# Listed edges by their column number: one look-up instead of two, and new orders of loads, sums and work

### Which function is being tuned?

```python
# layer 0: e = A = adj; ssp(x) = softplus(x) - log 2
g = exp(coeff * (e[:, :, :, None] - offsets) ** 2)       # 64 Gaussians of each edge
h = ssp(einsum('bijg,fg->bijf', g, W1) + b1)
Wf = einsum('bijf,gf->bijg', h, W2) + b2
rf = einsum('bjd,fd->bjf', r, Wa)                        # r = x
y = einsum('bjf,bijf->bif', rf, Wf * A * A)
y = einsum('bid,ed->bie', ssp(einsum('bif,df->bid', y, Wd1) + bd1), Wd2) + bd2
x = layernorm(x + y)
# layer 1
adj = adj + I;  d = adj.sum(axis=2) ** -0.5
x = layernorm(x + einsum('bnm,bme->bne', d[:, :, None] * adj * d[:, None, :], x @ weight) + bias)
```

### Which lines change?

Each listed edge now carries its column number. `max_index` on VectorE gives the place of each of the 16 ranks, and the 13 for the lists are kept in `rows`, beside the values, a base and now the projected features, in the place of the adjacency row. So one look-up of 155 columns (13 values, base, 13 columns, 128 features) takes the place of one with 142 and another with 128, and `list_features` with its copies is gone. The one-hot matrix of a listed edge compares the numbers 0 to 127 with the column instead of an adjacency row with the value. `match_replace` stands in for the masked product behind the first eight ranks. The loads of weights go out on the queue of SyncE, in another order and cut otherwise; the adjacency of the first four graphs comes in two halves. The sum that guards the exponential comes from ScalarE's accumulator in place of GpSimd additions; GpSimd's sums of adjacency and identity stand after other work; a flag for equal values in one column is new. The orders of all engines and the banks that hold each result are new.

```diff
+BASE = RANKS
+COLUMN = BASE + 1
+FEATURE = COLUMN + REST
+ROW = FEATURE + P
...
-WARM = 6
+WARM = 5
...
-FIRST_SUM = [(1, 0), (0, 1), (5, 0), (0, 1)]
-LAST_SUM = [(3, 1), (4, 0), (0, 1), (5, 1)]
+FIRST_SUM = [(0, 0), (0, 1), (0, 1), (0, 1)]
+TWICE = FLAGS * GRAPHS + TAILS
+UNFIT = TWICE + GROUPS * GRAPHS * REST
+LAST_SUM = [(3, 1), (4, 1), (5, 0), (5, 1)]
...
-            return listed[h][:, n, q, REST + 1:LOOK], edgeL[h][:, n, q:q + 1], squareL[h][:, n, q:q + 1]
+            return places[:, :], columnL[h][:, n, q:q + 1], squareL[h][:, n, q:q + 1]
...
+            for pair in (0, 1):
+                eng.dma_start(A[0][:, 2 * pair:2 * pair + 2, :], adjT[pair * P:(pair + 1) * P, :]).then_inc(s_A[pair], 16)
+            eng.dma_start(CF[:, :], first).then_inc(s_first, 16)
+            eng.dma_start(CW[:, 0:2 * P], w2a).then_inc(s_w2, 16)
+            eng.dma_start(XT[0][:, :, :], xT[0:P, :]).then_inc(s_XT[0], 16)
+            eng.dma_start(A[1][:, :, :].rearrange("p (b a) c -> p b (a c)", b=2),
...
                 eng.wait_ge(dve_value[h], at(VALUE, 0, "dval"))
                 eng.wait_ge(dve_count[h], at(COUNT, 0, "base"))
+                eng.wait_ge(dve_column[h], len(COLUMNS))
+                eng.wait_ge(*taken(f"proj{h}"))
...
-            def list_features(h, l):
-                stay = f"lrf{h}{l}"
-                wait(eng, *vacant(stay))
-                eng.wait_ge(*taken(f"proj{h}"))
-                eng.wait_ge(dve_pick[h], GRAPHS)
-                for q in range(GRAPHS):
-                    last = eng.matmul(bank(stay)[:, bass.ts(q, P)], pick[h][:, q, bass.ts(l, P)], RF[h][:, q, :],
...
             last.then_inc(s_warm, 1)
             spread(0)
-            idles("deg0", 1)
             degrees(0)
             lin1(0)
+            degrees(1)
             project(0)
-            degrees(1)
+            centred()
+            turn("direct", 0)
             project(1)
-            turn("direct", 0)
             starts(0)
-            lin2(0, 0)
             spread(1)
             lin2(0, 1)
+            lin2(0, 0)
+            lin1(1)
+            folded()
+            look_up(0, 0, 0)
             bd_product()
-            centred()
-            starts(1)
-            look_up(0, 0, 0)
-            turn("direct", 1)
             look_up(0, 1, 0)
-            lin1(1)
-            spread(2)
-            list_features(0, 0)
+            messages(0, 0, 0)
             look_up(0, 1, 1)
...
+            messages(5, 0, 2)
             tail_lin2(1, 0)
-            tail_out(0)
-            messages(4, 0, 3)
+            tail_lin1(2)
+            residual(2, 0)
             messages(5, 1, 3)
-            messages(5, 0, 2)
+            tail_lin2(2, 0)
             tail_lin1(3)
             residual(3, 0)
             tail_out(1)
-            messages(4, 0, 2)
-            messages(0, 1, 2)
             tail_lin2(3, 0)
-            tail_lin1(2)
-            residual(2, 0)
-            tail_lin2(2, 0)
-            tail_out(3)
             count_bad()
             tail_out(2)
+            tail_out(3)
...
-            def copy_list_features(h, l):
-                stay = f"lrf{h}{l}"
-                eng.wait_ge(*full(stay))
-                eng.activation(LRF[h][:, l, :, :], bank(stay)[:, :].rearrange("p (a b) -> p a b", b=P), ACT.Copy).then_inc(empties(stay), 1)
...
-                eng.activation(of(UE, t), bank(stay)[:, 0:len(TAIL_GRAPHS[t]) * P], ACT.Exp).then_inc(empties(stay), 1)
+                eng.activation(of(UE, t), bank(stay)[:, 0:len(TAIL_GRAPHS[t]) * P], ACT.Exp, accum_out=steepest_[:, t:t + 1])\
+                   .then_inc(empties(stay), 1)
...
-                        last = eng.scalar_tensor_tensor(left[h][:, q, :], OFF[h][:, q, :], ranks[h][:, q, 7:8], OFF[h][:, q, :],
-                                                        ALU.is_lt, ALU.mult)
+                        last = eng.match_replace(left[h][:, q, :], ranks[h][:, q, 0:8], OFF[h][:, q, :], 0.0)
...
+            def columns(h, stage):
+                if stage == "column":
+                    eng.wait_ge(dve_column[h], at(COLUMNS, 0, "lower"))
+                    eng.tensor_copy(rows[h][:, :, COLUMN:FEATURE], where[h][:, :, DIRECT:RANKS]).then_inc(dve_column[h], 1)
+                else:
+                    i = COLUMNS.index(stage)
+                    eng.wait_ge(dve_rank[h], at(RANK, 0, ("top", "more")[i]))
+                    wait(eng, dve_column[h], i)
+                    eng.memset(spare[:, 4 + 2 * TAILS + 2 * h + i:5 + 2 * TAILS + 2 * h + i], 0.0)
+                    for q in range(GRAPHS):
+                        last = eng.max_index(where[h][:, q, 8 * i:8 * i + 8], ranks[h][:, q, 8 * i:8 * i + 8], (OFF, left)[i][h][:, q, :])
+                    last.then_inc(dve_column[h], 1)
...
+                    eng.wait_ge(dve_value[h], at(VALUE, 0, "dval"))
+                    eng.tensor_tensor(twice[:, h, :, :], ranks[h][:, :, DIRECT:RANKS], rows[h][:, :, DIRECT:RANKS], ALU.not_equal).then_inc(dve_twice, 1)
...
-                    eng.tensor_tensor(worth[h][:, :, :, :], match[h][:, :, :, :], listed[h][:, :, :, 0:REST], ALU.mult).then_inc(dve_listed[h], 1)
+                    both_ = listed[h][:, :, :, 0:2 * REST + 2].rearrange("p l q (f r) -> p (l q) f r", f=2)[:, :, :, 0:REST]
+                    eng.tensor_tensor(worth[h].rearrange("p l q f r -> p (l q) f r"),
+                                      match[h].rearrange("p l q r -> p (l q) r").unsqueeze(2).broadcast_to([P, LISTS * GRAPHS, 2, REST]),
+                                      both_, ALU.mult).then_inc(dve_listed[h], 1)
                 if stage == "edge":
                     eng.wait_ge(dve_listed[h], at(LISTED, 0, "value"))
-                    eng.reduce_sum(edgeL[h].rearrange("p l q -> p (l q)"), worth[h].rearrange("p l q r -> p (l q) r"), AX.X)\
-                       .then_inc(dve_listed[h], 1)
+                    eng.reduce_sum(found_edge[h].rearrange("p l q f -> p (l q f)"), worth[h].rearrange("p l q f r -> p (l q f) r"),
+                                   AX.X).then_inc(dve_listed[h], 1)
...
-            bias_columns()
             mask(0)
             rank(0, "top")
+            split_direct(0, "hi")
+            columns(0, "upper")
+            split_direct(0, "rest")
             rank(0, "left")
-            split_direct(0, "hi")
+            split_direct(0, "mid")
             rank(0, "more")
-            split_direct(0, "rest")
+            split_direct(0, "lo")
+            rank(1, "top")
             counts(0, "found")
-            split_direct(0, "mid")
-            rank(1, "top")
-            split_direct(0, "lo")
+            columns(0, "lower")
             counts(0, "count")
+            columns(0, "column")
             split_direct(1, "hi")
+            columns(1, "upper")
+            counts(0, "base")
+            value(0, "differ")
             rank(1, "left")
+            message(0, 1)
+            picks(0, 0)
+            value(0, "dval")
+            picks(0, 1)
+            bias_columns()
+            picks(0, 2)
+            message(0, 0)
+            second_bias()
+            picks(0, 3)
...
-            def steepest(t):
-                eng.wait_ge(*taken(f"t1_{t}"))
-                for g in TAIL_GRAPHS[t]:
-                    wait(eng, s_steep, g)
-                    eng.tensor_tensor(steepest_[:, :], steepest_[:, :], UE[:, g, :], ALU.add).then_inc(s_steep, 1)
...
-                eng.tensor_scalar(flagged_[:, :], flags.rearrange("p a b -> p (a b)"), -1.0 if force_dense else 0.0, None, ALU.is_gt)
-                eng.wait_ge(s_steep, OWN)
-                eng.tensor_scalar(unfit[:, :], steepest_[:, :], STEEP, None, ALU.is_gt).then_inc(s_judged, 1)
-                eng.wait_ge(s_judged, 2)
-                some = unfit[:, 0:FLAGS * GRAPHS]
-                eng.tensor_tensor(some, some, flagged_[:, :], ALU.add).then_inc(s_judged, 1)
+                eng.tensor_scalar(unfit[:, 0:FLAGS * GRAPHS], flags.rearrange("p a b -> p (a b)"), -1.0 if force_dense else 0.0, None, ALU.is_gt)
+                for t in range(TAILS):
+                    eng.wait_ge(*taken(f"t1_{t}"))
+                eng.wait_ge(dve_twice, GROUPS)
+                eng.tensor_copy(unfit[:, TWICE:UNFIT], twice.rearrange("p h q r -> p (h q r)"))
+                eng.tensor_scalar(unfit[:, FLAGS * GRAPHS:TWICE], steepest_[:, :], STEEP, None, ALU.is_gt).then_inc(s_judged, 1)
...
-            adj_eye(0)
             diag_squares()
             diag_hot(0)
+            diag_hot(1)
             mask(1)
-            diag_hot(1)
-            adj_eye(1)
             degree()
             biased_features(0)
             biased_features(1)
-            steepest(0)
-            steepest(1)
-            steepest(2)
-            steepest(3)
+            adj_eye(0)
+            adj_eye(1)
```

(278 more changed lines are left out.)

150 lines of the change are left out of this document (65 added, 85 removed), and 16 rows, old and new, of the table STAYS.

### What did one profiled run look like?

One profiled execution on the slowest core, in us unless ns is written; L12 is line 12 of the kernel. 1 busy time (PEld: TensorE's weight loads), 2 busy tenths in 40 slices (PEclk: granted clock), 3 DMA queues, 4 the chain that ended last, 5 costly groups with the idle time before them and its releaser, 6 DMA issues.

```text
span 75.0 us, 1457 instructions; the slowest of 8 cores (73.4 to 75.0 us)
## 1 busy us (share of the span) xinstructions
PE 64.2 (86%) x427; PEld 51.0 (68%) x427; DVE 50.0 (67%) x226; ACT 49.9 (67%) x113; POOL 20.2 (27%) x53
## 2 busy tenths in 40 slices
PE   3999998599999999899999999999999999826000
PEld 1298577588499993899588955699999997413000
DVE  2107999999999999999700430004489999997700
ACT  0608669689999999988399859987735045560400
POOL 6899682920005910000000000072004000290000
PEclk9999999999999999999999999999999999995555
DMA  0699700000000000000000000000000000032030
GB/s 1 140 272 235 249 0 0 4 0 0 0 9 0 0 4 0 0 0 0 9 0 0 0 0 0 0 0 0 0 0 13 0 0 0 0 144 70 9 76 3
DMA packets 2042, 2.32 MB, mean 31 GB/s; under 512 B 232, under 2 KB 1392, under 8 KB 2032
## 3 DMA queue, kind: packets, MB, share of 16 engines
q1 hardware_dynamic: 1728, 1.97, 8.7%
q10 hardware_dynamic: 304, 0.24, 1.5%
HBM read 1.68 MB, written 0.52 MB: 29 GB/s over the span
## 4 chain that ended last, share of the span: by engine, by line
PE 53%; DVE 21%; ACT 6%; DMA 6%; issue 4%; POOL 2%; ACTq 1%; POOLq 0%
PE bank L455 15%; PE bank L438 12%; DMA first_weights<-first 6%; DVE hot L988 4%; PE bank L429 4%; PE bank L485 4%; PE bank L476 4%; DVE left L911 3%; PE bank L467 3%; DVE ranks L918 3%; DVE Z L1005 2%; PE bank L495 2%; PE bank L368 2%; ACT dist L687 2%; ACT listed L692 1%
## 5 line engine op out<-in xcount | busy, mean ns | idle before, releaser
L1333 POOL TENSOR_TENSOR steepest<-steepest,UE 128x128 f32<-128x128 f32 x8 | 3.7, 457 | 35.8 <-ACT UE L722 35.0
L438 PE MATMUL bank<-later_weights,H 128*128 128x128 f32 x96 | 12.7, 277 | 0.0
L438 PEld LDWEIGHTS bank<-later_weights,H 128*128 128x128 f32 x96 | 11.8, 192 | 0.4
L1005 DVE TENSOR_TENSOR Z<-bank,RF 128x512 f32<-128x512 f32 (+1 forms) x10 | 5.8, 578 | 8.4 <-PE bank L438 8.4
L455 PEld LDWEIGHTS bank<-hot,Z 128*128 128x128 f32 x80 | 9.6, 192 | 2.1 <-issue 2.0
L455 PE MATMUL bank<-hot,Z 128*128 128x128 f32 x80 | 10.3, 278 | 0.4 <-DVE Z L1005 0.4
L657 ACT ACTIVATE EX<-bank,first_weights 128x512 f32<-128x512 f32 x12 | 7.9, 697 | 3.1 <-PE bank L429 3.1
L665 ACT ACTIVATE H<-EX,halfc 128x512 f32<-128x512 f32 x12 | 8.8, 731 | 1.0 <-PE bank L438 0.9
L672 ACT ACTIVATE bank<-b_rows 128x512 f32<-128x512 f32 x12 | 7.3, 615 | 0.3 <-DVE Z L1005 0.3
L429 PE MATMUL bank<-G,first_weights 64*128 64x512 f32 x24 | 7.4, 698 | 0.0
L988 DVE TENSOR_SCALAR hot<-rows,ranks,squareD 128x128 f32<-128x128 f32 x24 | 7.1, 362 | 0.0
(11 more groups left out here) (149 smaller groups left out, 129.2 us busy)
## 6 DMA issues: line engine op xcount, KB each, us to landing
A<-adjT SPq DMA_DIRECT2D x2, 256.0 KB, 4.9
XT<-x_features SPq DMA_DIRECT2D x2, 256.0 KB, 5.6
out_nodes<-OUT SPq DMA_DIRECT2D x1, 256.0 KB, 2.4
later_weights<-weights SPq DMA_DIRECT2D x1, 192.0 KB, 5.9
later_weights<-weights ACTq DMA_DIRECT2D x1, 128.0 KB, 5.6
out_nodes<-OUT SPq DMA_DIRECT2D x1, 128.0 KB, 1.8
out_nodes<-OUT SPq DMA_DIRECT2D x2, 64.0 KB, 2.5
first_weights<-first ACTq DMA_DIRECT2D x1, 102.0 KB, 4.6
```

What stands on the lines that cost most here:

```text
L438: last = eng.matmul(bank(stay)[:, bass.ts(p, P)], H[i][:, bass.ts(p, P)], W2T, start=False, stop=p == SLOTS - 1, skip_group_check=True)
L1005: last = eng.tensor_tensor(into, from_, rf, ALU.mult)
```

### What were the times without the change?

| | before |
|---|---|
| time, median of 3 | 78.21 us (77.21 to 78.25) |
| profiled execution: its time, span of its slowest core | 76.82 us, 75.0 us |
| busy over the span: TensorE, VectorE, ScalarE, GpSimd | 64.2, 50.0, 49.9, 20.2 us |
| TensorE busy in 20 to 30, 30 to 40, 40 to 50 us | 9.82, 9.71, 10.00 us |
| VectorE busy in 6 to 12, 12 to 20, 20 to 30, 30 to 40, 40 to 50 us | 5.89, 7.98, 9.87, 6.88, 1.38 us |
| ScalarE: copies of the list features out of the banks | 4, 2.5 us |
| TensorE's granted clock, 0 to 66 us, and 66 to 75 us | 1.00, 0.59 |

### What was predicted before the run?

TensorE was taken to bound the kernel from 20 us until the tails, so removed matmuls count nearly whole. Sum: 78.2 - 4.6 + 0.4 - 0.3 + 1.3 - 1.5 = 73.5 us, range 71.0 to 76.3.

### Faster or slower?

New time over old: 0.924, so faster.

| | before | after |
|---|---|---|
| time, median of 4 | 77.91 us (77.21 to 78.25) | 71.92 us (71.34 to 72.07) |
| ratio | | 0.924 (0.914 to 0.934) |
| profiled execution: time, span of its slowest core | 76.82, 75.0 us | 71.82, 70.1 us |
| median span of the 8 cores | 74.5 us | 68.85 us |
| TensorE, VectorE, ScalarE, GpSimd busy | 64.2, 50.0, 49.9, 20.2 us | 60.8, 54.0, 48.4, 16.2 us |

A forecast was written before the change was run, and what follows sets the result against it.

The forecast's parts named there:

- the 0.3 us counted for the last: On TensorE, before it has real work: two warm-up matmuls of about 0.6 us each go, given 0.3 us gain.
- The removed matmuls counted at 4.6 us, less 0.4 us for the wider look-up: On TensorE: 32 instructions of the second look-up go, 4.6 us gained; widening from 142 to 155 columns costs 0.4 us.
- VectorE's added work charged at 1.3 us: On VectorE, full from 6 to 30 us: net load 3.4 us less 1.5 us, of which 1.3 us of 1.9 costs time.
- the credit against it: On VectorE: bias columns moved behind the ranks, which then need not wait for first weights and columns; 1.5 us credited.
- The end at 1.5 us less: Last exponential to count matmul shrinks from 3.5 to about 1.5 us; the last graph's normalisation then ends it, 1.5 us gained.
- The way to slower, that VectorE's load lands whole on the chain: VectorE's extra 3.4 us lands whole, max_index costs twice a MAX8 (4.5 us more), eating gains in matmuls and end: 79.0 us.
- the 79.0 us named: Whole kernel's time in the strongest way to slower; slower was given a chance of 0.03.
- the credit for the bias columns: On VectorE: 1.5 us taken off its net load of 3.4 us because the bias columns move behind the ranks.

### Why was the prediction right, and which steps of it missed?

The prediction was 73.5 us with a range of 71.0 to 76.3; measured were 71.92 us against 77.91 before. Direction and range held. But three terms of the sum were off, two gains too large and one cost that was none, and the sum had no term at all for the new orders of the engines. That it came within 1.6 us is in part luck.

**Main cause.** Two things are shown to make the kernel faster. First, TensorE lost 16 look-up matmuls: with just this work put back, the changed kernel took 75.23 us instead of 71.92, so they are worth 3.3 us. Second, VectorE's front end starts earlier: with just the bias columns put back ahead of VectorE's first other work it took 74.11 us, 2.2 us more. Neither was enough with the old orders of the engines: with those of TensorE, ScalarE and VectorE, and the matmuls still gone, the kernel took 80.5 us, slower than before the change. The parts overlap and are not to be added up. Which engine's new order matters most, and what the new loads, the missing ScalarE copies (2.5 us) and the two missing warm-up matmuls bring, was not tried; the 0.3 us counted for the last is not shown by any run.

**The removed matmuls counted at 4.6 us, less 0.4 us for the wider look-up.** The mechanism was right, the size was not: in the kernel with them put back, a pair of instructions of 128 columns takes 0.22 us in the chain, 3.5 us for 16 pairs. The 4.6 us were busy time, in which the records of neighbouring groups overlap: in the kernel before, a group of eight counts 1.16 us busy, but the next group starts 1.0 us behind it. (By these starts the four groups took about 4.0 us before; why the put-back work is cheaper than that was not tried.) The widening fits: a pair with 128 columns takes 0.22 us and one with 155 columns 0.265 us, so one with 142 columns about 0.245 us, and 16 x 0.02 = 0.3 us. (An estimate from those two.)

**VectorE's added work charged at 1.3 us.** This step was wrong. The added work is about as large as said (3.4 us said, VectorE is busy 4 us more), and so is its price: with each max_index done twice, 4.2 us more, the kernel took 74.67 us and the median span grew by 3.0 us, 0.65 to 0.7 us for each added one. What was wrong is the credit against it. The prediction gave 1.5 us for making the bias columns behind the ranks (the largest values of each column); it named the wait for the first weights but gave it nothing. In fact the ranks started 4.2 us earlier in the median of the cores (4.19 instead of 8.42 us) and 3.2 us earlier on the slowest (5.25 instead of 8.45 us, where the weights landed at 5.97 us). With the bias columns first again they start at 7.78 us, so that one call is 3.6 of the 4.2 us. Besides, VectorE no longer stood beside GpSimd's sums of adjacency and identity: before, one product of 64 columns took 0.90 us with such a sum beside it, and 0.22 us on a core where it came ahead of the sum; four masked products took 2.36 us in one place and 1.13 us in another. With the sums at the front again, the kernel took 72.27 us, 0.35 us more: a small part by itself, and less than the kernel before varied between sessions (0.9 us). The Trainium skill, "GPSIMD Engine Reference", section "Key points", says that GpSimd shares its SBUF interfaces with VectorE and that instructions with two SBUF inputs or in a two-port mode contend; the 0.90 against 0.22 us agree. Taken together, the part ahead of the tails did not get dearer but cheaper even without the removed matmuls: the kernel with them put back started the last tail's first linear layer at 62.16 us, against 63.75 us before, in the median of the cores. That holds all the rest of the change, the new orders too, and not VectorE's front end alone.

**The end at 1.5 us less.** Too much. The stretch from the last exponential to the count matmul did shrink as said, from 3.55 to 1.55 us on the slowest cores. But from the last tail's first linear layer to the end it was 10.65 us before and 10.24 after, 0.4 us. On the slowest core TensorE leaves the chain at 61.36 us, and it then runs through VectorE's sums and norms of the last graphs. With GpSimd's sums back it was 11.1 us from that layer to the end, 0.85 us more, and the kernel took 72.56 us, 0.6 us more. Why the end gained only half of that was not tried: the new order of the tails may give it back.

**The way to slower, that VectorE's load lands whole on the chain.** It did not happen in this kernel. With the old orders something like it did, and gave 80.5 us, above the 79.0 us named. (The terms named for 79.0 us add up to 78.6 us with the credit for the bias columns and to 80.1 us without.) The prediction argued as if work taken off TensorE counted by itself; with the old orders TensorE waited 4.8 us on the slowest core for two results of VectorE, and the kernel was slower than the one before although the matmuls were gone.

### What carries over to other kernels?

When work moves from the engine that is full all along to one that is full only at the start, price the matmuls by their spacing in the chain, not by their busy time. Then look at what stands ahead of the receiving engine's first useful result: a wait for a DMA that this result doesn't need, small constants, another engine on the same memory interface. Give a change of order a term of its own, since here the order decided whether the removed work was a gain or not. Check it on all cores, since one core's chain can show TensorE without a gap where the others show a front end on VectorE and ScalarE.

### What did the runs show of the hardware?

- A short wait of TensorE can be followed by a lower clock. With the bias columns first, TensorE waited 1.8 us on core 1, was busy 2.29 of 4 us in 8 to 12 us, and its granted clock was 0.62 in the next 4 us and 0.52 in the 4 us behind them, about 1.2 of 2.4 GHz. Core 5 waited 0.5 us there, was busy 3.69 of 4 us and kept 1.00. 16 matmuls took 3.71 against 1.98 us, the spans were 73.0 and 70.7 us. But core 6, with a wait of 1.1 us and 2.25 of 4 us busy, kept 1.00 too, so the busy time of this one stretch does not tell the cores apart. The Trainium skill, "TensorE: Matmul & The Clock Gate", section "What's actually happening", has these two levels, and says that a hardware block chooses between them by how busy TensorE has been; the drop behind the wait agrees.
- The first matmuls of the same program ran at different speeds on the cores of one execution of the changed kernel, four of 512 columns in 2.01 us on core 5 and in 1.13 us on core 4, though the granted clock reads 1.00 in both rows. Core 3 began as late as core 5 (4.66 and 4.72 us) but had these four in 1.12 us; it started its look-ups 1.0 us earlier and ended at 69.9 instead of 70.1 us. Why the speeds differ is not shown.
- A tiny VectorE conversion, 12 values for each partition, took 1.42 us beside a GpSimd sum of 1.28 us and 0.17 us elsewhere. max_index and match_replace on 128 columns come at one each 0.26 us.
